# Expert results scattered to token order by GpSimd, one bank for the first expert layer, and the experts in one block inside the attention loop

## The chip, the core and the metric

The program runs on one core of one Trainium2 chip. The time is device microseconds of one execution. Besides the time there is a profiled execution, of which the trace keeps each instruction's start and duration on TensorE (PE, with its weight loads as PEld), VectorE (DVE), ScalarE (ACT), GpSimd (POOL) and SyncE (SP, which issues DMAs).

## The reference

All arrays are float32. `x` is 2 x 2048 x 128, which is 4096 tokens. The layer norm of `x` goes into two branches, and both are added to `x`:

```
xn  = layernorm(x)
out = x + attention(xn) + experts(xn)

attention: qkv = xn @ w_attn.T, 16 heads of 8, chunks of 64 tokens, rope on q and k
           p = softmax(q k^T / sqrt(8)) inside each chunk, y = p v, out = y @ w_proj.T
experts:   logits = xn @ gate_w + gate_b, the best 2 of 8 experts, softmax over the two
           out = sum over those two of weight * (gelu(xn @ w1[e] + b1[e]) @ w2[e] + b2[e])
```

The hidden layer of an expert has 512 columns.

## The kernel before

The 4096 tokens are 32 tiles of 128 rows. The kernel writes out one instruction order per engine by hand; engines meet by counting semaphores only, and each engine works through its own list strictly in that order.

**Attention** is a software pipeline over iterations `n`. For one tile: q and k of a pair of tiles (L481, every second iteration), rope on VectorE (L900, L901, L906, L918), masked copies of k on ScalarE (L614), scores into `s_ps` (L467, in two halves), maximum and subtraction on VectorE (L924, L931), the exponential in place on ScalarE (L640), eight transposes on TensorE (L496), a copy of them from PSUM on ScalarE (L631), products with v and the row sums into `y_ps` (L510, L516), reciprocal and product on VectorE (L893, L911), the projection (L524) and its addition to `acc` (L887).

**Routing** runs on VectorE in the first iterations. It gives every (token, choice) a slot, so that each of 71 slot tiles of 128 rows belongs to one expert. GpSimd then scatters the rows of `xn`, with the weight in a further column, into `slot_rows` in DRAM by 64 indirect DMAs (L383).

**Experts** run over the 71 slot tiles, in steps `n`. TensorE transposes tile `n` (L534), makes the first layer of tile `n-1` (L544, four matrix products) and the second layer of tile `n-2` (L555, four products that accumulate). Between them VectorE copies the transposed rows to `xsT` (L967), ScalarE applies Gelu four times (L649), VectorE adds the second bias into `ys` (L975) and copies the weights of the tile's expert into `wl` (L957), and ScalarE multiplies by the slot's weight (L662, with the weight fetched by L656). SyncE loads two slot tiles at a time (L325) and stores two results at a time to `slot_results` (L329). The first layer has two PSUM banks for tiles in turn (`hidden_bank`), so tile `n` is written while Gelu still reads tile `n-1`.

**Order of the stages** (`everything`): attention of the first 16 tiles, with the first 12 expert steps mixed into the last five iterations; the expert steps alone; the last steps mixed into the first iterations of the second 16 tiles; then attention of these, during which GpSimd gathers the results back into token order by 64 indirect DMAs (L409), two for each tile, and VectorE adds them to `acc` (L948). Both need all of `slot_results` to be written first.

Of the kernel before, what the change touches and what calls it, by code (L numbers as in the profile page):

```python
# [30 lines left out]
HALF = TILES // 2  # L31
# [15 lines left out]
ROW = C + 1  # L47
# [10 lines left out]
K_ALL = K_SUM + GRP + GRP // 2  # L58
# [6 lines left out]
def constants():  # L65
# [16 lines left out]
    for r in range(2):  # L82
        k[CHUNK * r:CHUNK * (r + 1), K_SUM + GRP // 2 + HD * r:K_SUM + GRP // 2 + HD * (r + 1)] = 1.0
    return k


def build(nc, x, w_attn, w_proj, gate_w, gate_b, w1, b1, w2, b2, consts, out):
    with ExitStack() as ctx:  # L88
# [3 lines left out]
        def sem(name):  # L92
# [3 lines left out]
        yg_dram = nc.dram_tensor("slot_results", [SLOT_TILES * P, C], F32).ap()  # L96
# [99 lines left out]
        zeroed, second_weights = sem("zeroed"), sem("second_weights")  # L196
        scattered = [sem(f"scattered{h}") for h in range(2)]
# [4 lines left out]
        v_done, vbd_ready, s_done, max_done, sub_done, exp_done = (  # L202
            sem("v_done"), sem("vbd_ready"), sem("s_done"), sem("max_done"), sem("sub_done"), sem("exp_done"))
# [4 lines left out]
        xs_in = [sem(f"xs_in{b}") for b in range(2)]  # L208
        xsT_done, xsT_ready, wl_ready = sem("xsT_done"), sem("xsT_ready"), sem("wl_ready")
        slot_w_ready, biased = sem("slot_w_ready"), sem("biased")  # L210
        h_done, hT_ready, yy_done, ys_ready = (
            sem("h_done"), sem("hT_ready"), sem("yy_done"), sem("ys_ready"))
        ys_out = [sem(f"ys_out{b}") for b in range(2)]

        gathered = [sem(f"gathered{b}") for b in range(2)]
# [8 lines left out]
        PAIR = 16 * 2 * TOP_K  # L224

        def at(n, k):
            return isinstance(n, int) and n == k

        def everything(eng, attention, experts, second_attention, between):

            for k in range(-2, HALF):
                attention(k, lambda s: 0 <= k - s < HALF)
                between(k)
            k = 0
            for i, share in enumerate(HEAD_SHARES):
                attention(HALF + i, lambda s: 0 <= HALF + i - s < HALF)
                for k in range(k, k + share):
                    experts(k, k % RING, lambda s: 0 <= k - s < SLOT_TILES)  # L240
                k += 1
            for k in range(EXPERTS_HEAD, SLOT_TILES - EXPERTS_TAIL):
                experts(k, k % RING, lambda s: 0 <= k - s < SLOT_TILES)
            k = SLOT_TILES - EXPERTS_TAIL
            for i in range(-2, TILES - HALF + LAG):
                if 0 <= i + 2 < len(TAIL_SHARES):
                    for k in range(k, k + TAIL_SHARES[i + 2]):
                        experts(k, k % RING, lambda s: 0 <= k - s < SLOT_TILES)
                    k += TAIL_SHARES[i + 2] > 0
                second_attention(HALF + i, lambda s: HALF <= HALF + i - s < TILES)  # L250

        def wait_from(eng, semaphore, value):

            if not isinstance(value, int) or value > 0:
                eng.wait_ge(semaphore, value)

        RING = 4
        LAG, EXPERTS_LAG = 5, 3
        EXPERTS_HEAD = 12
        EXPERTS_TAIL = 7  # L260
        HEAD_SHARES = (1, 2, 2, 2, 5)
        TAIL_SHARES = (3, 3, 2, 1, 1, 0, 0)


        EARLY = 8
        assert len(HEAD_SHARES) == LAG and sum(HEAD_SHARES) == EXPERTS_HEAD >= EARLY + EXPERTS_LAG
        assert sum(TAIL_SHARES) == EXPERTS_TAIL + EXPERTS_LAG and EARLY > sum(HEAD_SHARES[:-1])

        def early(n, s):

            return isinstance(n, int) and n - s < EARLY

        def row_bank(n):
            return qk_ps if early(n, 0) else m_ps

        def hidden_bank(n, a, f):

            if early(n, 1):
                return s_ps[:, 8 * a + 2 * f:8 * a + 2 * f + 2, :].rearrange("p a c -> p (a c)")
            return t_ps[:, 4 * a + f, :]  # L280

        def result_bank(n):
            return v_ps if early(n, 2) else y_ps
# [5 lines left out]
        def _(sp):  # L289
# [70 lines left out]
        def _(pool):  # L360
# [36 lines left out]
            for b in range(2):  # L397
                pool.wait_ge(ys_out[b], 16 * (SLOT_PAIRS // 2))
# [612 lines left out]
```

## Time and profile before

| what | value |
|---|---|
| time, median of 3 runs | 396.36 us (396.14 to 399.52) |
| the profiled execution: time / span of its instructions | 399.16 / 397.3 us |
| busy share of the span: PE, DVE, ACT, POOL | 81%, 73%, 61%, 34% |
| mean granted TensorE clock | 0.902 of full speed |

The span runs from the first to the last instruction of the profiled execution; 1.86 us of that execution's time lie around it. The profiled execution was 2.80 us slower than the median, so times in the trace are compared with 399.16, and a difference found there is added to 396.36.

### The profile page before, as it was taken

What the parts mean: (1) busy time and instruction counts of PE and PEld (TensorE: products, weight loads), DVE (VectorE), ACT (ScalarE), POOL (GpSimd) and SP (SyncE); (2) the same over time, 40 slices, a digit from 0 to 9 for tenths busy, and PEclk for the clock granted to TensorE, in tenths of its full rate; (3) what the DMA queues carried; (4) which work ended last, traced back from release to release, by engine and by line L of the source; (5) the groups of instructions that cost most, each with busy time, mean ns of one, the idle gap of its engine ahead of it and who ended that gap; (6) DMA issues with size and microseconds to landing.
All of it is one profiled execution on the core that took longest, in us unless ns stands there. A gap on an engine that the chain in (4) does not pass through costs nothing. (4 is left out here: it accounts for less than half of the span.)

```text
span 397.3 us, 10728 instructions
## 1 busy us (share of the span) xinstructions
PE 320.7 (81%) x3808; PEld 262.5 (66%) x3808; DVE 289.9 (73%) x618; ACT 241.7 (61%) x719; POOL 133.7 (34%) x147
## 2 busy tenths in 40 slices
PE   0865499888896086999999999999968997798882
PEld 0853256555554076999999999999944675555561
DVE  5877798999997045666666666666765799999895
ACT  3811346677675044677787887878665566656660
POOL 3500047777777500000000000000004777777740
PEclk9995559999999559999999999999997789989896
DMA  8999951111111101122222222222201123223321
GB/s 234 213 184 145 322 155 54 57 55 51 52 55 57 56 12 28 54 66 70 70 65 69 75 75 66 68 70 71 63 29 33 50 68 79 73 71 81 82 68 54
DMA packets 48705, 32.80 MB, mean 83 GB/s; under 512 B 4080, under 2 KB 45456, under 8 KB 48656
## 3 DMA queue, kind: packets, MB, share of 16 engines
q1 hardware_dynamic: 44560, 23.72, 25.7%
q0 software_dynamic: 4096, 8.43, 7.4%
q8 instruction: 31, 0.51, 0.6%
q14 instruction: 18, 0.15, 0.1%
HBM read 16.40 MB, written 15.73 MB: 81 GB/s over the span
## 5 line engine op out<-in xcount | busy, mean ns | idle before, releaser
L409 POOL DMA_INDIRECT sb_xn<-slot_results,sb_pos x32 | 30.9, 966 | 175.5 <-DMA slot_results<-sb_ys 166.1
L649 ACT ACTIVATE sb_hT<-t_ps,sb_wl 128x128 f32<-128x128 f32 x252 | 71.8, 368 | 27.0 <-PE t_ps L544 27.0
L383 POOL DMA_INDIRECT slot_rows<-sb_xn,sb_pos x64 | 62.1, 971 | 53.8 <-DVE sb_late L843 34.7
L957 DVE COPY sb_wl<-sb_expert_weights 128x1156 f32 x71 | 54.2, 763 | 27.0 <-issue 27.0
L467 PE MATMUL s_ps<-sb_km,sb_rot 32*64 32x256 f32 x512 | 47.6, 443 | 29.6 <-DVE sb_probs L931 29.4
L555 PE MATMUL y_ps<-sb_wl,sb_hT 128*128 128x128 f32 x504 | 66.8, 276 | 1.2 <-DVE sb_ys L975 0.6
L544 PE MATMUL t_ps<-sb_xsT,sb_wl 128*128 128x128 f32 x504 | 66.8, 276 | 0.1
L555 PEld LDWEIGHTS y_ps<-sb_wl,sb_hT 128*128 128x128 f32 x504 | 61.4, 192 | 1.8 <-issue 0.9
L544 PEld LDWEIGHTS t_ps<-sb_xsT,sb_wl 128*128 128x128 f32 x504 | 61.2, 192 | 0.4 <-DVE sb_xsT L967 0.3
L631 ACT COPY sb_probsT<-t_ps 128x1024 f32<-128x1024 f32 x32 | 32.4, 1013 | 30.0 <-PE t_ps L496 30.0
L640 ACT ACTIVATE sb_probs<-sb_probs 128x1024 f32<-128x1024 f32 x32 | 33.8, 1056 | 20.3 <-DVE sb_probs L931 20.3
L467 PEld LDWEIGHTS s_ps<-sb_km,sb_rot 32*64 32x64 f32 x512 | 15.1, 142 | 42.1 <-issue 26.8
L614 ACT ACTIVATE sb_km<-sb_rot,sb_consts 128x256 f32<-128x256 f32 x64 | 28.7, 499 | 22.1 <-DVE sb_rot L918 22.1
L496 PEld LDWEIGHTS t_ps<-sb_consts,sb_probs 128*128 128x128 f32 x256 | 31.8, 156 | 15.2 <-issue 13.8
L924 DVE TENSOR_REDUCE sb_mx<-s_ps 128x16 f32<-128x1024 f32 x32 | 39.0, 1219 | 3.5 <-PE s_ps L467 3.3
L496 PE MATMUL t_ps<-sb_consts,sb_probs 128*128 128x128 f32 x256 | 40.1, 307 | 1.2 <-ACT sb_probs L640 1.2
L931 DVE TENSOR_TENSOR sb_probs<-s_ps,sb_mx 128x1024 f32<-128x1024 f32 x32 | 39.0, 1220 | 0.6
L409 POOL DMA_INDIRECT sb_got<-slot_results,sb_pos x32 | 31.3, 979 | 9.8 <-issue 9.8
L628 ACT COPY sb_vbd<-v_ps 64x64 f32<-64x64 f32 x128 | 26.3, 206 | 12.9 <-PE v_ps L486 11.7
L975 DVE TENSOR_TENSOR sb_ys<-y_ps,sb_wl 128x128 f32<-128x128 f32 x63 | 18.4, 291 | 19.1 <-PE y_ps L555 16.0
L893 DVE RECIPROCAL sb_rsum<-y_ps 128x128 f32<-128x128 f32 x32 | 30.4, 951 | 2.4 <-PE y_ps L516 2.4
L662 ACT ACTIVATE sb_ys<-sb_ys,sb_slot_w 128x128 f32<-128x128 f32 x71 | 30.2, 425 | 0.0
(104 smaller groups left out, 449.1 us busy)
## 6 DMA issues: line engine op xcount, KB each, us to landing
slot_rows<-sb_zeros SPq DMA_DIRECT2D x1, 4644.0 KB, 32.9
sb_xs<-slot_rows SPq DMA_DIRECT2D x36, 129.0 KB, 2.2
slot_results<-sb_ys SPq DMA_DIRECT2D x35, 128.0 KB, 1.8
sb_expert_weights<-in_L_ffn_w SPq DMA_DIRECT2D x1, 2048.0 KB, 36.3
sb_expert_weights<-in_L_ffn_w SPq DMA_DIRECT2D x8, 256.0 KB, 5.8
out<-sb_acc SPq DMA_DIRECT2D x16, 128.0 KB
sb_acc<-in_L_attn_x SPq DMA_DIRECT2D x3, 384.0 KB, 5.9
slot_rows<-sb_xn,sb_pos POOLq DMA_INDIRECT x64, 2.3
```

What stands on the lines that cost most here:

```text
L383: pool.indirect_dma_start(xg_dram, bass.IndirectOffsetOnAxis(ap=pos[:, k, t:t + 1], axis=0), xn[:, t, :], None).then_inc(scattered[h], 16)
L409: pool.indirect_dma_start(got[k][:, t, :], None, yg_dram, bass.IndirectOffsetOnAxis(ap=pos[:, k, t:t + 1], axis=0)).then_inc(gathered[m % ...
L467: mm = pe.matmul(s_ps[cs, NJ * g:NJ * (g + 1), :], rot[gs, m // 2 % 2, 0, ks], km[gs, m // 2 % 2, :, ks], start=True, stop=True)
L496: mm = pe.transpose(t_ps[:, s, :], pr[:, b, 2 * s:2 * s + 2, :].rearrange("p h k -> p (h k)"), ident)
L544: mm = pe.matmul(hidden_bank(n, a, f), wl[:, (u - 1) % RING, f * P:(f + 1) * P], xsT[:, a, :], start=True, stop=True)
L555: mm = pe.matmul(result_bank(n)[:, 0, :], hT[:, b, f, :], wl[:, (u - 2) % RING, W_2 + f * C:W_2 + (f + 1) * C], start=(f == 0), stop=(f == ...
L631: act.copy(pT[:, b, :, :], t_ps[:, :, :]).then_inc(pT_ready, 1)
L640: act.activation(pr[:, a, :, :], pr[:, a, :, :], ACT.Exp, scale=SCALE).then_inc(exp_done, 1)
L649: ins = act.activation(hT[:, a, f, :], hidden_bank(n, a, f), ACT.Gelu, bias=wl[:, (u - 1) % RING, W_B1 + f:W_B1 + f + 1])
L924: dve.tensor_reduce(mx[:, :], s_ps[:, :, :], AX.X, ALU.max).then_inc(max_done, 1)
L931: dve.tensor_tensor(pr[:, a, :, :], s_ps[:, :, :], mx[:, :].rearrange("p (h a) -> p h a", a=1).to_broadcast([P, NJ * NG, CHUNK]), ALU.subt ...
L957: dve.tensor_copy(wl[:, u:u + 1, :], wall[:, bass.ds(e, 1), :]).then_inc(wl_ready, 1)
```

## The change

Four things change together.

- **Results.** The slot rows get one more column, the integer position of the result (`choice * 4096 + token`); unused slots hold a number that is out of range. After the second bias GpSimd multiplies `ys` by the slot's weight and scatters the 128 rows by an indirect DMA straight into `token_results`, in token order; rows out of range are dropped. ScalarE's L656 and L662, SyncE's stores L329 and the 64 gathers L409 are gone. SyncE reads `token_results` by ten plain DMAs when all is scattered, and VectorE adds in five groups (8, 8, 8, 4, 4 tiles) at the end of the last five iterations.
- **Exponential.** The in-place exponential is gone; TensorE transposes what L931 wrote, and ScalarE applies the exponential while it copies the transposes out of PSUM.
- **Banks.** The first expert layer has one bank, `m_ps`; the second layer shares `v_ps` with v and the projection; the transposes share `y_ps` with the attention products.
- **Order.** Attention is one loop over 32 tiles, in four parts per iteration. All 73 expert steps (71 and a lag of two) stand as one block behind the last part of iteration 18. Inside a step TensorE now does first layer, second layer, transpose. On VectorE the maximum and subtraction come before the reciprocal.

```diff
+        def everything(attention, experts, between):
+            done = 0
+            for n in range(-2, TILES + LAG):
+                for part in range(4):
+                    attention(n, part, lambda s: 0 <= n - s < TILES)
+                    due = expert_steps_due(n, part)
+                    for k in range(done, due):
+                        experts(k, lambda s: 0 <= k - s < SLOT_TILES)
+                    done = due
+                between(n)
...
+LAG, EXPERTS_LAG = 4, 2
+EXPERTS_AT = 18
+GROUPS = (0, 8, 16, 24, 28, TILES)
+def expert_steps_due(n, part):
+    steps = SLOT_TILES + EXPERTS_LAG
+    return steps if (n, part) >= (EXPERTS_AT, 3) else 0
```

GpSimd, behind its scatters of the rows:

```diff
-            for t in range(TILES):
-                m = t // 2
-                if t % 2 == 0 and m >= 2:
-                    pool.wait_ge(gathered[m % 2], PAIR * (m // 2))
-                for k in range(TOP_K):
-                    pool.indirect_dma_start(got[k][:, t, :], None, yg_dram,
-                                            bass.IndirectOffsetOnAxis(ap=pos[:, k, t:t + 1], axis=0)).then_inc(gathered[m % 2], 16)
+            for m in range(SLOT_TILES):
+                u, w = m % XS_RING, m % RING
+                pool.wait_ge(biased, m + 1)
+                pool.tensor_scalar(ys[:, w, :], ys[:, w, :], xs[:, u, WCOL:ICOL], None, ALU.mult).then_inc(scaled, 1)
+                pool.wait_ge(scaled, m + 1)
+                pool.indirect_dma_start(y_dram, bass.IndirectOffsetOnAxis(ap=xs[:, u, ICOL:ROW].bitcast(I32), axis=0),
+                                        ys[:, w, :], None, bounds_check=TOP_K * TOKENS - 1,
+                                        oob_is_err=False).then_inc(res_out[w], 16)
```

One expert step on TensorE (`bank_is_read` waits for whoever last reads the shared bank):

```diff
+            def experts(n, has):
                 if has(1):
+                    m = n - 1
                     pe.wait_ge(xsT_ready, n)
                     pe.wait_ge(wl_ready, n)
-                    wait_from(pe, hT_ready, n - 2)
+                    wait_from(pe, hT_ready, n - 1)
                     for f in range(FC):
-                        mm = pe.matmul(hidden_bank(n, a, f), wl[:, (u - 1) % RING, f * P:(f + 1) * P], xsT[:, a, :],
+                        mm = pe.matmul(m_ps[:, f, :], wl[:, m % RING, f * P:(f + 1) * P], xsT[:, m % 2, :],
                                        start=True, stop=True)
                     mm.then_inc(h_done, 1)
                 if has(2):
+                    m = n - 2
                     pe.wait_ge(hT_ready, n - 1)
+                    bank_is_read("v")
                     for f in range(FC):
...
                     mm.then_inc(yy_done, 1)
+                    shared_by["v"] = (biased, n - 1)
+                if has(0):
+                    q = n // 2
+                    pe.wait_ge(xs_in[q % (XS_RING // 2)], 16 * (q // (XS_RING // 2) + 1))
+                    bank_is_read("y")
+                    pe.transpose(y_ps[:, 2, :], xs[:, n % XS_RING, 0:C], ident).then_inc(xsT_done, 1)
+                    shared_by["y"] = (xsT_ready, n + 1)
```

The exponential on ScalarE, and the additions of the results on VectorE:

```diff
-                    act.copy(pT[:, b, :, :], t_ps[:, :, :]).then_inc(pT_ready, 1)
+                    act.activation(pT[:, b, :, :], t_ps[:, :, :], ACT.Exp, scale=SCALE).then_inc(pT_ready, 1)
...
-                    act.activation(pr[:, a, :, :], pr[:, a, :, :], ACT.Exp, scale=SCALE).then_inc(exp_done, 1)
...
+            def combine(g):
+                ts = slice(GROUPS[g], GROUPS[g + 1])
+                dve.wait_ge(got_in[g], 32)
+                dve.wait_ge(acc_done, GROUPS[g + 1])
+                dve.tensor_tensor(acc[:, ts, :], acc[:, ts, :], got[0][:, ts, :], ALU.add).then_inc(part_done, 1)
+                dve.wait_ge(part_done, g + 1)
+                dve.tensor_tensor(acc[:, ts, :], acc[:, ts, :], got[1][:, ts, :], ALU.add).then_inc(tile_done, 1)
```

TensorE's list for one expert step in the steady stretch, first before, then after (`xs` are slot rows, `hT` the Gelu outputs; brackets name the semaphores that a row waits for):

```order
L534 MATMUL m_ps<-sb_consts,sb_xs 128x128 [waits xsT_ready,xs_in1]
L544 MATMUL t_ps<-sb_xsT,sb_wl 128x128 [waits hT_ready,wl_ready,xsT_ready]
L544 MATMUL t_ps<-sb_xsT,sb_wl 128x128 x3
L555 MATMUL y_ps<-sb_wl,sb_hT 128x128 [waits biased,hT_ready]
L555 MATMUL y_ps<-sb_wl,sb_hT 128x128 x3
```

```order
L505 MATMUL m_ps<-sb_xsT,sb_wl 128x128 [waits hT_ready,wl_ready,xsT_ready]
L505 MATMUL m_ps<-sb_xsT,sb_wl 128x128 x3
L514 MATMUL v_ps<-sb_wl,sb_hT 128x128 [waits biased,hT_ready]
L514 MATMUL v_ps<-sb_wl,sb_hT 128x128 x3
L523 MATMUL y_ps<-sb_consts,sb_xs 128x128 [waits xsT_ready,xs_in1]
```

The transpose has moved from the front of a step to its end, so its next reader, the first layer of the same tile, follows directly. On VectorE the rows of an expert step keep their order, bias into `ys`, copy to `xsT`, weights into `wl`:

```order
L884 TENSOR_TENSOR sb_ys<-v_ps,sb_wl 128x128 [waits res_out0,yy_done]
L888 COPY sb_xsT<-y_ps 128x128 [waits xsT_done]
L866 TENSOR_LOAD sb_eid
L866 ISA x2
L869 ISA [waits biased]
L869 COPY sb_wl<-sb_expert_weights 128x1156
```

So the copy to `xsT` stands behind a row that waits for the second layer of this step (`yy_done`), and the transposed rows that it copies are now needed by the very next row of TensorE. For VectorE's list of one attention iteration with rope products, first before, then after:

```order
L887 TENSOR_TENSOR sb_acc<-sb_acc,m_ps 128x128 [waits o_done]
L893 RECIPROCAL sb_rsum<-y_ps 128x128 [waits y_done]
L900 TENSOR_TENSOR sb_rope_products<-qk_ps,sb_rope_table 128x512 [waits rot_done,qk_done]
L901 TENSOR_TENSOR sb_rope_products<-qk_ps,sb_rope_table 128x512
L911 TENSOR_TENSOR sb_yT<-y_ps,sb_rsum 128x128 [waits o_done,rsum_done]
L924 TENSOR_REDUCE sb_mx<-s_ps 128x16 [waits sub_done,s_done]
L931 TENSOR_TENSOR sb_probs<-s_ps,sb_mx 128x1024 [waits t_done,max_done]
```

```order
L821 TENSOR_TENSOR sb_rope_products<-qk_ps,sb_rope_table 128x512 [waits rot_done,qk_done]
L822 TENSOR_TENSOR sb_rope_products<-qk_ps,sb_rope_table 128x512
L834 TENSOR_REDUCE sb_mx<-s_ps 128x16 [waits sub_done,s_done]
L838 TENSOR_TENSOR sb_probs<-s_ps,sb_mx 128x1024 [waits t_done,max_done]
L846 RECIPROCAL sb_rsum<-y_ps 128x128 [waits yT_ready,y_done]
L850 TENSOR_TENSOR sb_acc<-sb_acc,v_ps 128x128 [waits o_done]
L856 TENSOR_TENSOR sb_yT<-y_ps,sb_rsum 128x128 [waits o_done,rsum_done]
```

The same seven rows stand in both; reciprocal, addition and product have moved behind the subtraction.

## Rows read from the trace of the kernel before

**Rows 1.** The chain that ended last: start us, us, what.
```profile
301.95 0.98 POOL sb_xn L409
...
394.47 0.43 DVE sb_acc L948
```
**Rows 2.** Busy time by stretch: PE, PEld, DVE, ACT, POOL, clock, DMA.
```profile
61.80:126.70 64.90, 56.18 (x995) 37.81 (x994) 59.57 (x89) 44.85 (x98) 49.57 (x53) 1.00 0.17 54
126.70:139.70 13.00, 0.02 (x1) 0.05 (x2) 0.23 (x1) 0.65 (x1) 7.05 (x8) 0.57 0.21 61
...
165.20:279.50 114.30, 112.50 (x999) 111.42 (x998) 73.35 (x177) 89.00 (x352) 0.00 (x0) 1.00 0.25 70
...
298.30:382.70 84.40, 73.14 (x1078) 48.65 (x1081) 72.99 (x119) 52.70 (x117) 61.55 (x64) 0.88 0.26 68
```
**Rows 3.** Timeline of two attention iterations: start us, us, engine, line.
```profile
69.24 1.22 DVE L931 TENSOR_TENSOR sb_probs<-s_ps,sb_mx 128x1024 f32<-128x1024 f32 x1
...
70.61 0.66 PE L467 MATMUL s_ps<-sb_km,sb_rot 32*64 32x256 f32 x8 [0.76 <-DVE sb_probs L931]
71.20 1.13 PE L481 MATMUL qk_ps<-sb_xnT,sb_wqk 128*128 128x256 f32 x4
...
72.37 0.69 DVE L900 TENSOR_TENSOR sb_rope_products<-qk_ps,sb_rope_table 128x512 f32<-128x512 f32 x1 [0.84 <-PE qk_ps L481]
...
75.02 1.22 DVE L931 TENSOR_TENSOR sb_probs<-s_ps,sb_mx 128x1024 f32<-128x1024 f32 x1
...
81.28 0.66 PE L467 MATMUL s_ps<-sb_km,sb_rot 32*64 32x256 f32 x8 [0.75 <-DVE sb_probs L931]
```
**Rows 4.** Timeline of one expert step in the steady stretch.
```profile
165.33 1.06 PE L544 MATMUL s_ps<-sb_xsT,sb_wl 128*128 128x128 f32 x8
...
166.22 1.06 PE L555 MATMUL v_ps<-sb_wl,sb_hT 128*128 128x128 f32 x8
166.28 0.76 DVE L957 COPY sb_wl<-sb_expert_weights 128x1156 f32 x1 [0.38 <-issue]
166.42 1.14 ACT L649 ACTIVATE sb_hT<-s_ps,sb_wl 128x128 f32<-128x128 f32 x4 [0.38 <-PE s_ps L544]
...
167.22 1.06 PE L544 MATMUL t_ps<-sb_xsT,sb_wl 128*128 128x128 f32 x8
167.31 0.29 DVE L975 TENSOR_TENSOR sb_ys<-v_ps,sb_wl 128x128 f32<-128x128 f32 x1 [0.27 <-PE v_ps L555]
...
167.52 0.28 DVE L967 COPY sb_xsT<-m_ps 128x128 f32<-128x128 f32 x1
```
**Rows 5.** Timeline where TensorE waits for the copy, then for Gelu.
```profile
288.67 0.28 DVE L967 COPY sb_xsT<-m_ps 128x128 f32<-128x128 f32 x1
...
289.01 1.16 PE L544 MATMUL t_ps<-sb_xsT,sb_wl 128*128 128x128 f32 x8
289.61 1.12 ACT L649 ACTIVATE sb_hT<-t_ps,sb_wl 128x128 f32<-128x128 f32 x4
...
290.78 1.16 PE L555 MATMUL y_ps<-sb_wl,sb_hT 128*128 128x128 f32 x8 [0.60 <-ACT sb_hT L649]
```
**Rows 6.** TensorE's timeline at both ends of the expert stage.
```profile
145.87 1.92 PE L544 MATMUL s_ps<-sb_xsT,sb_wl 128*128 128x128 f32 x8
...
293.62 1.41 PE L467 MATMUL s_ps<-sb_km,sb_rot 32*64 32x256 f32 x16
```
**Rows 7.** GpSimd's groups: busy us, mean ns, idle before.
```profile
L383 POOL DMA_INDIRECT slot_rows<-sb_xn,sb_pos x64 | 62.1, 971 | 53.8 <-DVE sb_late L843 34.7 <-issue 18.6 <-POOL sb_xn L391 0.6
...
L370 POOL TENSOR_TENSOR sb_mshift<-sb_nmean,sb_rstd 128x6 f32<-128x6 f32 x3 | 0.6, 197 | 0.2
...
L391 POOL COPY sb_xn<-sb_wt 128x16 f32<-128x16 f32 x2 | 0.5, 226 | 0.0
```
**Rows 8.** Timeline of a weight copy beside a scatter.
```profile
126.00 1.05 POOL L383 DMA_INDIRECT slot_rows<-sb_xn,sb_pos  x1 [0.30 <-issue]
126.18 0.75 DVE L957 COPY sb_wl<-sb_expert_weights 128x1156 f32 x1
```

More of the change, by code:

```diff
@@ L83, in constants @@
         k[CHUNK * r:CHUNK * (r + 1), K_SUM + GRP // 2 + HD * r:K_SUM + GRP // 2 + HD * (r + 1)] = 1.0
+    for c in range(TOP_K):
+        k[:, K_TOKEN + c * TILES:K_TOKEN + (c + 1) * TILES] = c * TOKENS + np.arange(TILES)[None, :] * P + row[:, None]
     return k
@@ L252, in wait_from @@
         def wait_from(eng, semaphore, value):
-            if not isinstance(value, int) or value > 0:
+            if value > 0:
                 eng.wait_ge(semaphore, value)
[L257 to L267, printed above, removed]
@@ L380, in scatter @@
             def scatter(k, h):
-                for t in range(h * HALF, (h + 1) * HALF):
+                for t in range(h * TILES // 2, (h + 1) * TILES // 2):
                     pool.indirect_dma_start(xg_dram, bass.IndirectOffsetOnAxis(ap=pos[:, k, t:t + 1], axis=0),
@@ L453, in route_counts, with bank_is_read @@
                     pe.wait_ge(route, ROUTE_READ)
-            def attention(n, has):
-                b, a = n % 2, 1 - n % 2
-                def scores(groups):
-                    m = n - 1
-                    here = P * (m % 2)
-                    for g in groups:
-                        gs = slice(GRP * g, GRP * (g + 1))
+            shared_by = {"v": (wT_copied, 0), "y": (wT_copied, 0)}
+            def bank_is_read(bank):
+                semaphore, value = shared_by[bank]
+                wait_from(pe, semaphore, value)
@@ new lines, in scores @@
+            def scores(m, groups):
+                here = P * (m % 2)
+                for g in groups:
+                    gs = slice(GRP * g, GRP * (g + 1))
+                    for c in range(2):
+                        cs = slice(CHUNK * c, CHUNK * (c + 1))
+                        ks = slice(here + CHUNK * c, here + CHUNK * (c + 1))
+                        mm = pe.matmul(s_ps[cs, NJ * g:NJ * (g + 1), :], rot[gs, m // 2 % 2, 0, ks], km[gs, m // 2 % 2, :, ks],
+                                       start=True, stop=True)
+                return mm
@@ L476, in attention @@
-                if n % 2 == 0 and has(-2):
-                    pair = (n + 2) // 2
-                    wait_from(pe, prod_done, pair)
-                    for s in range(2):
-                        mm = pe.matmul(qk2_ps[:, s, :], wqk[:, s, :], xnT[:, 2 * pair * P:2 * (pair + 1) * P], start=True, stop=True)
-                    mm.then_inc(qk_done, 1)
-                if has(2):
-                    wait_from(pe, vbd_ready, n - 2)
-                    pe.matmul(v_ps[:, 0, :], xnT[:, (n - 2) * P:(n - 1) * P], wv[:, :], start=True, stop=True).then_inc(v_done, 1)
@@ new lines, in route_some @@
+            def route_some(n, part):
+                for k in range(SHARES[n + 2] * part // 4, SHARES[n + 2] * (part + 1) // 4):
+                    next(the_routing, None)
+            def combine(g):
+                ts = slice(GROUPS[g], GROUPS[g + 1])
+                dve.wait_ge(got_in[g], 32)
[3 more added lines that the diff above has]
+                dve.tensor_tensor(acc[:, ts, :], acc[:, ts, :], got[1][:, ts, :], ALU.add).then_inc(tile_done, 1)
@@ L980, in experts_between, with experts @@
+            def experts(n, has):
+                if n == 0:
                     dve.wait_ge(wall_in, 16 * (E + 2))
```

444 lines of the change are left out of this document (179 added, 265 removed).

## The prediction

> **What bounds the kernel now.** I read the chain of waits first. From 301.95 to 382 us it runs on GpSimd alone: 64 gathers one behind the other, then VectorE's last additions, which end at 394.47 + 0.43 = 394.90 us [rows 1]. That reads as if removing the gathers were worth 80 us. The busy time by stretch says otherwise: in those 84.4 us VectorE is busy for 72.99 and TensorE for 73.14 [rows 2], so attention itself would take nearly as long with no gather at all. I then cut the span into stages and took the limit of each. In the first attention stage VectorE is busy for 59.57 of 64.90 us; then comes a hole of 13 us in which three engines wait for the row scatters; in the steady expert stage TensorE is busy for 112.50 of 114.30 us [rows 2]. What the change does to the length of one expert step, 71 times over, outweighs the rest, so I read the step row by row.
>
> **The expert step.** Before, a step is as long as TensorE's own work: first layer at 165.33, next first layer at 167.22, 1.89 us [rows 4]. The copy to `xsT` of a tile is made a whole second layer ahead of its use, and Gelu has a bank of its own, so no wait shows. After, two loops close that were open.
>
> The first goes through VectorE. The first layer of tile m cannot start before `xsT` of m is copied. On VectorE that copy stands behind the second bias of tile m-2, which waits for the second layer of m-2, which stands on TensorE behind the first layer of m-1, which itself waited for the copy before. Going round: copy's end to the first product 0.06 us (288.67 + 0.28 to 289.01) [rows 5]; first layer to second layer 0.89 us when weights are loaded ahead (165.33 to 166.22) [rows 4], and 0.10 more when it starts from a wait, since its group then lasts 1.16 instead of 1.06 [rows 5]; second layer to bias 1.09 us (166.22 to 167.31), bias to copy 0.21, the copy 0.28 [rows 4]. The sum is 0.06 + 0.99 + 1.09 + 0.21 + 0.28 = 2.63 us.
>
> The second goes through the single bank: first layer to Gelu 1.09 + 0.10, four Gelus 1.14, Gelu to the next product 0.05 (289.61 + 1.12 to 290.78) [rows 4, 5], 2.38 us. It fits inside the first, so the one bank alone is not what ends last.
>
> VectorE's weight copy begins 1.04 us before the bias and lasts 0.76 [rows 4]; it ends before the second layer's result is there and stays hidden. ScalarE loses L656 and L662 and has only Gelu, 1.14 of 2.63; that gain lies beside the loop and brings nothing. The slot loads run up to eight tiles ahead on SyncE; eight steps are 21 us, and their waits (bias, scaling, scatter, then the load) are each a few us, so I cost them at nothing.
>
> **GpSimd's step.** A tile costs it one scaling of 128x128 elements, a wait for its own semaphore, and one indirect DMA. The DMA is 0.97 us, with 0.30 us before the next instruction [rows 7, 8]. The scaling is not in the trace. From below it is 0.23 us (a copy of 16 columns), from above 1.81 (the same copy scaled by its columns); I take 0.55, because 6 columns take 0.197 and 16 take 0.226 [rows 7], so 2.9 ns per column on a fixed part of 0.18, and with two semaphore waits of about 0.14 each 2.1 us in all. That lies under 2.63 and is hidden behind the loop above, with 0.5 us in hand. Where the scaling is 1.1 us or more, the cover is gone and GpSimd sets the step.
>
> A weight copy ran beside a scatter once: the scatter took 1.05 instead of 0.97 us, the copy 0.75, as alone [rows 7, 8]. The Trainium skill (GPSIMD Engine Reference, 8. Key points) says that GpSimd shares its SBUF interfaces with VectorE and that the two contend when VectorE is in a two-port mode or has two SBUF inputs. By that rule the scaling could be held for a whole weight copy, which is the first rival below; the row, with 0.08 us, bears it out weakly for a DMA, and no row shows it for arithmetic.
>
> **Attention.** The exponential leaves ScalarE's list (1.06 us per tile), but neither VectorE nor TensorE waited for it. What sets a pair of iterations is this: subtraction to scores 1.37 us (69.24 to 70.61), scores to q and k 0.59, these to rope 1.17 (71.20 to 72.37), rope to the next subtraction 2.65 (72.37 to 75.02), and then the odd iteration, 81.28 - 1.37 - 75.02 = 4.89; 10.67 in all [rows 3]. VectorE idles 0.84 in it, while q and k are made. After, the reciprocal, the addition and the product follow the subtraction instead, but TensorE's scores still wait for the subtraction, and rope still waits for q and k: 1.37 + 0.59 + 1.17. Behind rope the product is gone, so 2.65 - 0.2 = 2.45; the odd iteration gains that product, and the shuffle now stands directly before the addition that reads it, some 0.1 to 0.2 more: 5.1. The sum is 10.7; I take the same 10.67. The bound from below is VectorE without idling, 10.67 - 0.84 = 9.83.
>
> **The sum, stage by stage.** Up to the first layer of the first tile: iteration 6 starts at 70.61 [rows 3] and iteration 18 six pairs later, at 70.61 + 6 x 10.67 = 134.6. Its product on VectorE comes 6.4 us later (4.2 to the subtraction, 2.2 to the product); the weights of tile 0 (0.2, then 0.38 and 0.76 as in [rows 4]), the copy of its rows and the step to TensorE (0.35) give 142.7, against 145.87 before [rows 6]: -3.2, with three more attention iterations done. The scatters are over at 139 and the hole of 13 us is filled.
>
> Expert block: 70 steps of 2.63 and, for the last tile, 2.38 + 0.99 to the end of its second layer: 187.5, so attention resumes at 330.2. Before, from 145.87 to 293.62, 147.75 us [rows 6], which held four attention iterations too. This stage is +39.8.
>
> Rest of attention: iteration 19 alone 4.6 (no rope wait at its head), 20 to 27 four pairs, 42.7, then 28 and 29 in 10.67. From iteration 30 VectorE has three maxima with subtraction (2.4 each), five times reciprocal, addition and product (1.3), and ten group additions: six of 1024 columns and four of 512, by L931's 1.22 and L900's 0.69 [rows 3] 7.3 + 2.8; with 3.4 us of waiting for TensorE and a started chain that is 27.1. Sum 85.1 us, against 394.90 - 293.62 = 101.3: -16.2. The ten loads of `token_results` have some 60 us between the block and the first group addition and cost nothing.
>
> Altogether -3.2 + 39.8 - 16.2 = +20.4 us. The profiled execution becomes 399.16 + 20.4; on the median, 2.80 us lower, 396.36 + 20.4 = 416.8 us. Some 1% (4 us) is what a measurement of this kernel can tell from no change.
>
> **Rivals.**
> - *GpSimd sets the step.* If the scaling has to wait out one weight copy per tile, its step is 2.1 + 0.76 = 2.9 us, 71 x 0.27 = 19 us more: 436. For it: the scaling's price, which no row shows. Against it: 0.5 us in hand, and a scatter that stretched by 0.08 us only beside a weight copy.
> - *The clock falls in the expert block.* TensorE would work 2.15 of 2.63 us, 82%, with a gap in each step. It held 1.00 at 87% busy (61.8 to 126.7) and stood at 0.88 in the late attention stage, with rows at 87% that themselves include slow ones [rows 2]. A product group at 1.2 GHz lasts 1.92 instead of 1.06 (145.87) [rows 6], so a step there would be 2.63 + 2 x 0.86 = 4.35. With a quarter of the time at that level, as 0.88 means, 71 tiles take 71 / (0.75/2.63 + 0.25/4.35) = 207 instead of 187: 437.
> - *Only the single bank counts.* If the copy to `xsT` did not stand in the loop, the step would be 2.38: 417 - 71 x 0.25 = 399, no change. Against it: the order of VectorE's list.
> - *Not slower: TensorE stays the bound.* The place is the same loop; if handing over between TensorE, VectorE and ScalarE cost less than the rows show, the step would be TensorE's own 0.99 + 0.89 + 0.27 = 2.15 and the time 417 - 71 x 0.48 = 383. It decides from a step of 2.34 down (20.4 / 71 = 0.29 under 2.63). Against it: both loops, 2.63 and 2.38, are over that, and each is made of durations that repeat.
> - *The reordering frees VectorE in attention,* to 9.83 per pair: 11 pairs x 0.84 = 9 us less, 408.
>
> **How the numbers follow.** Forecast 0.50; GpSimd 0.15; clock 0.15; only the bank 0.08; VectorE freed 0.06; not slower 0.06. Faster by over 1% is the case of 383 alone, 0.06; within 1% is the case of 399, 0.08; the others, 0.86, are slower. The range reaches from 399 to 440: it holds the bank's case, the freed one, and both slow rivals, and leaves out the fast one and a scaling near its upper bound.
>
> **What would show it.** In the steady expert stretch TensorE's first layers should stand 2.6 us apart, each waiting for VectorE's copy to `xsT`, with Gelu long done; an interval of 2.4 with ScalarE as the releaser means the bank, 2.9 or more with waits for `res_out` or `scaled` means GpSimd, and a granted clock under 1.00 means the third rival. Iterations of attention should stay at 10.7 per pair, ScalarE's exponential at about 1.05 us, and no engine should wait for the loads of the results. If the steps stand at 2.2 or less the prediction is wrong in its main term.

## Result: 6% slower, and the profile after

The changed kernel takes 423.75 us (median of 4 runs, 422.53 to 424.51), the kernel before 397.94 in the same comparison: 1.063 times as long, 95% interval 1.0532 to 1.0728. The forecast of 416.8 us was 7 us short, in the right direction and within its range. The profiled execution took 424.51 us, its span is 422.7 (before 397.3), the mean granted clock 0.938.

First the timeline of one expert step in the steady stretch; columns as in [rows 4].

```profile
201.16 1.16 PE L505 MATMUL m_ps<-sb_xsT,sb_wl 128*128 128x128 f32 x8 [0.47 <-DVE sb_xsT L888]
...
202.16 1.06 PE L514 MATMUL v_ps<-sb_wl,sb_hT 128*128 128x128 f32 x8
202.36 1.14 ACT L589 ACTIVATE sb_hT<-m_ps,sb_wl 128x128 f32<-128x128 f32 x4 [1.49 <-PE m_ps L505]
202.39 1.03 POOL L367 DMA_INDIRECT token_results<-sb_ys,sb_xs  x1 [0.77 <-POOL sb_ys L365]
...
203.25 0.29 DVE L884 TENSOR_TENSOR sb_ys<-v_ps,sb_wl 128x128 f32<-128x128 f32 x1 [1.01 <-PE v_ps L514]
203.46 0.28 DVE L888 COPY sb_xsT<-y_ps 128x128 f32<-128x128 f32 x1
203.65 0.60 POOL L365 TENSOR_SCALAR sb_ys<-sb_ys,sb_xs 128x128 f32<-128x128 f32 x1 [0.23 <-DVE sb_ys L884]
...
203.80 1.16 PE L505 MATMUL m_ps<-sb_xsT,sb_wl 128*128 128x128 f32 x8 [0.47 <-DVE sb_xsT L888]
```

From first layer to first layer 2.64 us, against 1.89 in [rows 4]. Read it as a loop: from the first layer 1.00 to the second layer, 1.09 to the bias, 0.21 to the copy, 0.34 to the next first layer. VectorE waits 1.01 us for TensorE and TensorE 0.47 for VectorE; Gelu ends at 203.50, 0.30 ahead of the first layer that needs its bank. GpSimd goes through scaling, a wait for its own semaphore and the scatter, and waits for VectorE for only 0.23 us.

The waits between 160 and 320 us (in total, times, longest) show that this is every step: 61 of 61 first layers wait for the copy, none for Gelu.

```profile
ACT sb_hT L589 <- PE m_ps L505: 90.8, 61, 1.5
DVE sb_ys L884 <- PE v_ps L514: 57.3, 61, 1.0
POOL token_results L367 <- POOL sb_ys L365: 45.7, 59, 0.8
...
PE m_ps L505 <- DVE sb_xsT L888: 28.8, 61, 0.5
```

The ends of the stages, which answer to [rows 6] and [rows 1], from the timelines of TensorE and VectorE:

```profile
142.26 0.33 PE L523 MATMUL y_ps<-sb_consts,sb_xs 128*128 128x128 f32 x1 [2.15 <-DMA sb_xs<-slot_rows]
143.60 1.16 PE L505 MATMUL m_ps<-sb_xsT,sb_wl 128*128 128x128 f32 x8 [1.01 <-DVE sb_xsT L888]
...
146.09 2.04 PE L505 MATMUL m_ps<-sb_xsT,sb_wl 128*128 128x128 f32 x8 [1.22 <-ACT sb_hT L589]
...
333.77 0.66 PE L430 MATMUL s_ps<-sb_km,sb_rot 32*64 32x256 f32 x8
...
419.30 0.69 DVE L804 TENSOR_TENSOR sb_acc<-sb_acc,sb_got 128x512 f32<-128x512 f32 x1
```

Up to the first layer 143.60 - 145.87 = -2.27; the block 190.17 against 147.75, +42.42; from there to the last addition 86.22 against 101.28, -15.06; behind it 2.71 instead of 2.40. Together +25.4 us, the difference of the spans.

Busy time by stretch, columns as in [rows 2], for the first three steps and the rest of the block:

```profile
143.60:153.80 10.20, 8.13 (x44) 7.28 (x44) 3.43 (x8) 3.43 (x12) 1.82 (x3) 0.67 0.03 9
153.80:333.77 179.97, 147.87 (x1164) 131.69 (x1164) 87.46 (x202) 77.76 (x272) 114.22 (x136) 1.00 0.17 48
```

TensorE is busy for 82% of the block at a granted clock of 1.00; only at its start is the clock 0.67, and there the first layer's group lasts 2.04 us, as at the 1.2 GHz level in [rows 6] (1.92).

GpSimd's groups (busy us, mean ns, idle before) answer to [rows 7]:

```profile
L367 POOL DMA_INDIRECT token_results<-sb_ys,sb_xs x71 | 73.9, 1040 | 56.6 <-POOL sb_ys L365 53.5 <-issue 3.1
...
L365 POOL TENSOR_SCALAR sb_ys<-sb_ys,sb_xs 128x128 f32<-128x128 f32 x71 | 45.7, 644 | 24.0 <-DVE sb_ys L884 22.7
```

Attention has kept its length. A pair of iterations, from the scores behind one subtraction to those two iterations on, is 81.15 - 70.53 = 10.62 us ([rows 3] give 10.67):

```profile
70.53 0.66 PE L430 MATMUL s_ps<-sb_km,sb_rot 32*64 32x256 f32 x8 [0.57 <-DVE sb_probs L838]
...
81.15 0.66 PE L430 MATMUL s_ps<-sb_km,sb_rot 32*64 32x256 f32 x8 [0.57 <-DVE sb_probs L838]
```

### The profile page after: what moved, and what is told of

Its sections match the earlier page's. It is cut to its first block and busy times, and to the rows that moved or that the text cites. A ratio compares the mean times of both kernels' runs of the same rounds, so it can differ in the third digit from the quotient of the medians.

```text
span 422.7 us, 10170 instructions
## 1 busy us (share of the span) xinstructions
PE 332.3 (79%) x3808; PEld 260.3 (62%) x3808; DVE 290.3 (69%) x597; ACT 182.3 (43%) x545; POOL 192.2 (45%) x228
## 5 line engine op out<-in xcount | busy, mean ns | idle before, releaser
L589 ACT ACTIVATE sb_hT<-m_ps,sb_wl 128x128 f32<-128x128 f32 x284 | 81.2, 369 | 110.3 <-PE m_ps L505 110.3
L505 PE MATMUL m_ps<-sb_xsT,sb_wl 128*128 128x128 f32 x568 | 83.8, 292 | 34.7 <-DVE sb_xsT L888 33.5
L505 PEld LDWEIGHTS m_ps<-sb_xsT,sb_wl 128*128 128x128 f32 x568 | 70.2, 195 | 51.6 <-DVE sb_xsT L888 51.6
L367 POOL DMA_INDIRECT token_results<-sb_ys,sb_xs x71 | 73.9, 1040 | 56.6 <-POOL sb_ys L365 53.5
L514 PE MATMUL v_ps<-sb_wl,sb_hT 128*128 128x128 f32 x568 | 76.0, 277 | 0.5 <-DVE sb_ys L884 0.5
L514 PEld LDWEIGHTS v_ps<-sb_wl,sb_hT 128*128 128x128 f32 x568 | 70.0, 194 | 0.6 <-ACT sb_hT L589 0.6
L365 POOL TENSOR_SCALAR sb_ys<-sb_ys,sb_xs 128x128 f32<-128x128 f32 x71 | 45.7, 644 | 24.0 <-DVE sb_ys L884 22.7
L574 ACT ACTIVATE sb_probsT<-t_ps 128x1024 f32<-128x1024 f32 x32 | 32.8, 1024 | 27.0 <-PE t_ps L465 26.9
L480 PE MATMUL y_ps<-sb_probsT,sb_vbd 128*32 128x64 f32 x1024 | 22.6, 234 | 1.1 <-DVE sb_yT L856 1.1
L486 PE MATMUL y_ps<-sb_probsT,sb_consts 128*32 128x128 f32 x512 | 21.7, 291 | 0.0
```

What stands on the lines that cost most here:

```text
L365: pool.tensor_scalar(ys[:, w, :], ys[:, w, :], xs[:, u, WCOL:ICOL], None, ALU.mult).then_inc(scaled, 1)
L367: pool.indirect_dma_start(y_dram, bass.IndirectOffsetOnAxis(ap=xs[:, u, ICOL:ROW].bitcast(I32), axis=0), ys[:, w, :], None, bounds_check=T ...
L505: mm = pe.matmul(m_ps[:, f, :], wl[:, m % RING, f * P:(f + 1) * P], xsT[:, m % 2, :], start=True, stop=True)
L514: mm = pe.matmul(v_ps[:, 1, :], hT[:, m % 2, f, :], wl[:, m % RING, W_2 + f * C:W_2 + (f + 1) * C], start=(f == 0), stop=(f == FC - 1))
L589: ins = act.activation(hT[:, m % 2, f, :], m_ps[:, f, :], ACT.Gelu, bias=wl[:, m % RING, W_B1 + f:W_B1 + f + 1])
```

## Experiments

**Theory:** the loop through VectorE's copy to `xsT` sets the step. **Rivals:** the single bank sets it; GpSimd sets it. Each run changes the changed kernel, the last one in the table the kernel before; two more runs, on the exponential and the place of the block, stand behind the table's runs. Ratios are to the kernel before, with 95% intervals. "Copy first" means that TensorE's transpose and VectorE's copy of it stand at the front of a step; the ring is the set of slot-row buffers (`XS_RING`, 8 where nothing is said).

| run | copy first | banks | scaling on | step, us | median, us | ratio |
|---|---|---|---|---|---|---|
| changed kernel | no | 1 | GpSimd | 2.64 | 423.75 | 1.063 [1.0532, 1.0728] |
| transpose first | yes | 1 | GpSimd | 2.67 | 425.41 | 1.0667 [1.0603, 1.0731] |
| two banks | no | 2 | GpSimd | 2.64 | 421.95 | 1.0589 [1.0534, 1.0643] |
| both | yes | 2 | GpSimd | 2.8 | 427.74 | 1.0714 [1.065, 1.0777] |
| both, ring of 16 | yes | 2 | GpSimd | 2.84 | 435.85 | 1.094 [1.0866, 1.1014] |
| scaling moved only | no | 1 | ScalarE | 2.63 | 425.34 | 1.0692 [1.0644, 1.0741] |
| first, scaling moved | yes | 1 | ScalarE | 2.45 | 411.92 | 1.0366 [1.0309, 1.0422] |
| all three (ring of 16) | yes | 2 | ScalarE | 1.90 | 375.19 | 0.9423 [0.9373, 0.9473] |
| before, one bank | - | 1 | ScalarE | 2.46 | 433.76 | 1.0869 [1.0772, 1.0966] |

**Transpose first.**

```diff
 TensorE:  if has(0): transpose of tile n            # moved to the front of the step
           if has(1): first layer of tile n - 1
           if has(2): second layer of tile n - 2
 VectorE:  if has(0):
               dve.wait_ge(xsT_done, n + 1)
+              wait_from(dve, h_done, n - 1)
               dve.tensor_copy(xsT[:, n % 2, :], y_ps[:, 2, :])     # moved to the front
               copy_weights(n)
```

> The changed kernel with another order within one expert step, nothing else: TensorE transposes slot tile n at the start of the step, ahead of the first layer of tile n-1 and the second layer of tile n-2, and VectorE copies the transposed tile first, ahead of the weight copy and the bias. One bank for the first layer stays. Theory (the loop through VectorE's copy of the transposed tile sets the 2.635 us step): that copy now runs beside the 1 us first layer of another tile, so the step falls until the next limit takes over, the Gelu loop of the single bank (2.38) or GpSimd's chain of scaling, wait and scatter (0.60 + 0.77 + 1.03 = 2.40): 71 steps x 0.23 us = about 16 us less, 407 us, between 404 and 412. Rival, the single bank sets the step already: 2.63 stays, 424 us. Rival, GpSimd sets it: 2.63 stays, 424 us.

425.41 us, no gain: the theory's 407 missed, and the time is that of the rivals. Where nothing else waits the step is indeed 2.45 us (first layers at 201.04, 203.50, 205.95), but between 160 and 320 us 14 transposes wait for slot rows, which cannot be loaded before GpSimd has scattered. GpSimd's groups there, and the wait:

```profile
L367 POOL DMA_INDIRECT token_results<-sb_ys,sb_xs x60 | 67.5, 1125 | 48.0 <-POOL sb_ys L365 44.9 <-issue 3.1
...
L365 POOL TENSOR_SCALAR sb_ys<-sb_ys,sb_xs 128x128 f32<-128x128 f32 x60 | 43.3, 722 | 2.8
...
L503 PE MATMUL y_ps<-sb_consts,sb_xs 128*128 128x128 f32 x61 | 17.5, 287 | 14.7 <-DMA sb_xs<-slot_rows 14.7
```

Busy or waiting for its own scaling, GpSimd fills the 160 us (67.5 + 48.0 + 43.3 + 2.8 = 161.6, with what hangs over the ends): 60 tiles, 2.67 us each. So the 2.40 reckoned for it was too low. Where GpSimd never waits for another engine and nothing of its own is lengthened, its scalings stand 2.46 us apart (210.94 and 213.40). On the mean scaling and scatter have become longer, 722 and 1125 ns against 644 and 1040, since both now meet VectorE's weight copy more often (last section).

**Two banks.**

```diff
-                    wait_from(pe, hT_ready, n - 1)
+                    wait_from(pe, hT_ready, n - 2)
+                    if m == 1:
+                        pe.wait_ge(pT_ready, EXPERTS_AT - 1)
-                        mm = pe.matmul(m_ps[:, f, :], ...
+                        mm = pe.matmul((t_ps if m % 2 else m_ps)[:, f, :], ...
```

> The changed kernel with two banks for the first expert layer again (odd slot tiles in a bank that attention's transposes leave idle during the block), the wait of the first layer on the Gelu one tile later, nothing else. Theory (loop through VectorE's copy): the waits for Gelu are not what TensorE waits for, the step stays 2.63 us and the time 424 us within 2 us. Rival, the single bank sets the step: it falls to GpSimd's 2.40 us, 407 us. Rival, GpSimd sets it: no change, 424 us; this run does not tell the theory from this rival, the one with the transpose first does.

421.95 us; its interval overlaps that of the changed kernel. The timeline has the same 2.64 us and the same wait for the copy, so the bank does not set the step:

```profile
200.55 1.16 PE L507 MATMUL t_ps<-sb_xsT,sb_wl 128*128 128x128 f32 x8 [0.47 <-DVE sb_xsT L890]
...
203.19 1.16 PE L507 MATMUL m_ps<-sb_xsT,sb_wl 128*128 128x128 f32 x8 [0.47 <-DVE sb_xsT L890]
```

**Both, and then with a longer ring** (`XS_RING` 16 instead of 8).

> The changed kernel with both edits: transpose and its copy first, and two banks. Theory: with the copy hidden and the Gelu loop open, TensorE alone would need some 1.9 us a step, so GpSimd's chain sets the step: 2.40 us, 407 us, the same as with the transpose first alone to within 3 us. Rival, GpSimd's 0.77 us wait ahead of the scatter is only the slack of a free engine: the step falls to about 1.9 to 2.1 us, 375 to 387 us.

> The kernel with the transpose first and two banks (scaling on GpSimd, 427.7 us), with a ring of 16 slot rows instead of 8, nothing else. In that kernel TensorE waited for slot loads, which wait for the scatters that free the ring. Theory, GpSimd's throughput of scaling, wait and scatter (2.6 to 2.8 us a step) is the limit, and the loads only pass it on: the longer ring moves the same wait to VectorE's bias, which waits for the ring of results: 425 to 429 us. Rival, the delay from scatter to load is the limit, and the ring hides it: the step falls towards 1.9 to 2.4 us, 375 to 410 us.

The first gave 427.74 us, 20 more than expected; the second 435.85, 7 more than the upper end of its theory and far from its rival. Both theories missed the time; the two rivals missed it by more. The longer ring takes the waits for slot rows away (36.2 us of TensorE in the 160 us of the first run), and VectorE's bias waits for the ring of results (the four buffers of `ys`) instead, 49.3 us in 55 waits; that part is as the theory had it, and GpSimd's throughput is the limit. Its groups in the second run between 160 and 320 us:

```profile
L871 DVE COPY sb_wl<-sb_expert_weights 128x1156 f32 x57 | 60.5, 1061 | 22.4 <-issue 22.4
L367 POOL DMA_INDIRECT token_results<-sb_ys,sb_xs x56 | 58.0, 1036 | 44.9 <-POOL sb_ys L365 41.8 <-issue 3.1
L365 POOL TENSOR_SCALAR sb_ys<-sb_ys,sb_xs 128x128 f32<-128x128 f32 x57 | 55.6, 976 | 2.7
```

The scaling takes 976 ns and the weight copy 1061, against 600 and 760 in the step shown for the changed kernel. VectorE's timeline, with two of its weight copies:

```profile
252.43 0.29 DVE L889 TENSOR_TENSOR sb_ys<-v_ps,sb_wl 128x128 f32<-128x128 f32 x1 [1.02 <-DMA token_results<-sb_ys,sb_xs]
...
253.30 0.96 DVE L871 COPY sb_wl<-sb_expert_weights 128x1156 f32 x1 [0.37 <-issue]
...
255.93 1.17 DVE L871 COPY sb_wl<-sb_expert_weights 128x1156 f32 x1 [0.38 <-issue]
```

And GpSimd's timeline of the same steps, where the scalings begin while those copies run:

```profile
252.66 1.02 POOL L367 DMA_INDIRECT token_results<-sb_ys,sb_xs  x1 [0.78 <-POOL sb_ys L365]
253.73 1.00 POOL L365 TENSOR_SCALAR sb_ys<-sb_ys,sb_xs 128x128 f32<-128x128 f32 x1
255.50 1.02 POOL L367 DMA_INDIRECT token_results<-sb_ys,sb_xs  x1 [0.77 <-POOL sb_ys L365]
256.56 1.01 POOL L365 TENSOR_SCALAR sb_ys<-sb_ys,sb_xs 128x128 f32<-128x128 f32 x1
```

GpSimd's step is 0.98 + 0.77 + 1.04 + 0.05 (from scatter to scaling) = 2.84 us, with no other idling. VectorE's bias is now released by a scatter that has landed, and its weight copy starts 0.87 us behind the bias (252.43 and 253.30), so it falls at much the same place of GpSimd's step each time. That the longer ring is 8 us slower for this reason is read from these rows; no run varied that place alone.

**Scaling moved to ScalarE, nothing else.**

```diff
 GpSimd:
-                pool.wait_ge(biased, m + 1)
-                pool.tensor_scalar(ys[:, w, :], ys[:, w, :], xs[:, u, WCOL:ICOL], None, ALU.mult).then_inc(scaled, 1)
 ScalarE, behind Gelu (EXPERTS_LAG = 3):
+                if has(3):
+                    m = n - 3
+                    act.wait_ge(biased, m + 1)
+                    act.activation(ys[:, m % RING, :], ys[:, m % RING, :], ACT.Copy,
+                                   scale=xs[:, m % XS_RING, WCOL:ICOL]).then_inc(scaled, 1)
```

> The changed kernel, with only the scaling by the routing weight moved from GpSimd to ScalarE (behind Gelu, one slot tile later); the order within the step and the single bank stay. With the transpose first, GpSimd turned out to be busy or waiting on itself all the time (1.13 scaling and scatter issue included, 2.6 to 2.7 us a step, longer than the 2.40 reckoned), so two theories are left. Theory, two limits of about the same size stand one behind the other, the loop through VectorE's copy (2.635) and GpSimd's chain (2.62 to 2.7 when it runs freely): relieving GpSimd alone gives nothing, the step stays 2.63 us and the time 421 to 425 us. Rival, GpSimd alone sets the step of the changed kernel: it falls to the single bank's 2.40 to 2.45 us, 408 to 411 us.

425.34 us, the theory of two limits. GpSimd now waits for ScalarE 84.9 us of the 160, and the step has not moved:

```profile
200.09 1.16 PE L503 MATMUL m_ps<-sb_xsT,sb_wl 128*128 128x128 f32 x8 [0.47 <-DVE sb_xsT L892]
...
202.72 1.16 PE L503 MATMUL m_ps<-sb_xsT,sb_wl 128*128 128x128 f32 x8 [0.47 <-DVE sb_xsT L892]
```

**Transpose first and scaling moved.**

> The changed kernel with the transpose and its copy first and the scaling on ScalarE, but still one bank for the first layer. Theory of the two limits: both are gone, and the single bank's Gelu loop is left, seen as 2.45 us between undisturbed steps of the run with the transpose first: 424 - 71 x 0.185 = 411 us, between 407 and 414. Rival, the bank costs nothing even then: about 374 us as with both banks. Rival, a loop of VectorE remains: 424 us.

411.92 us, as expected: with both limits gone TensorE waits for Gelu in nearly every step (64 times in the 160 us), and the single bank's loop sets the step, 2.45 us.

```profile
201.60 1.13 PE L510 MATMUL m_ps<-sb_xsT,sb_wl 128*128 128x128 f32 x8 [0.32 <-ACT sb_hT L587]
...
204.05 1.13 PE L510 MATMUL m_ps<-sb_xsT,sb_wl 128*128 128x128 f32 x8 [0.32 <-ACT sb_hT L587]
```

**All three, with a ring of 16.**

> Both edits, and the scaling by the routing weight moved from GpSimd to ScalarE, behind Gelu and one slot tile later; GpSimd only issues the scatters (1.03 us each); the ring of slot rows has 16 places instead of 8, so that the later scatters hold up no load. Theory: ScalarE has room (1.14 us of Gelu and about 0.3 us for the scaling in a step), TensorE sets the step as in the kernel before, 1.89 to 1.95 us: 424 - 71 x 0.70 = 374 us, between 370 and 382, faster than the kernel before too (398 us). Rival, GpSimd is bound by the scatter itself (issue and wait about 1.8 us) or the scattered rows by the queue: 2.1 to 2.4 us, 387 to 407 us. Rival, the stage is bound elsewhere (slot loads, VectorE): a step over 2.4 us.

375.19 us, faster than both kernels, where the theory had 374. The ring is a fourth edit here; added to the two edits above it brought no gain (427.74 to 435.85), and all three with a ring of 8 were not run. TensorE stands without a gap again:

```profile
200.67 1.06 PE L512 MATMUL m_ps<-sb_xsT,sb_wl 128*128 128x128 f32 x8
...
201.57 1.06 PE L521 MATMUL v_ps<-sb_wl,sb_hT 128*128 128x128 f32 x8
...
202.57 1.06 PE L512 MATMUL t_ps<-sb_xsT,sb_wl 128*128 128x128 f32 x8
```

**The kernel before with one bank.**

```diff
-                return s_ps[:, 8 * a + 2 * f:8 * a + 2 * f + 2, :].rearrange("p a c -> p (a c)")
-            return t_ps[:, 4 * a + f, :]
+                return s_ps[:, 2 * f:2 * f + 2, :].rearrange("p a c -> p (a c)")
+            return t_ps[:, f, :]
-                    wait_from(pe, hT_ready, n - 2)
+                    wait_from(pe, hT_ready, n - 1)
```

> The kernel before with one edit of the change alone: the first expert layer has one bank, and waits for Gelu of the tile just ahead. Theory: TensorE's 1.89 us step becomes the loop of first layer, wake-up, Gelu, wake-up, 2.38 to 2.45 us, so that 71 steps take 35 to 40 us longer: 398 + 35 to 40 = 433 to 438 us. Rival, part of it is hidden, since the scaling on ScalarE and the short groups of steps between attention tiles lie in its gaps: 415 to 425 us. Rival, one bank costs nothing: 398 us.

433.76 us (432.41 to 441.72), as the theory had it. The one bank alone makes the kernel before slower than the whole change does:

```profile
230.28 1.13 PE L544 MATMUL t_ps<-sb_xsT,sb_wl 128*128 128x128 f32 x8 [0.32 <-ACT sb_hT L649]
...
232.74 1.13 PE L544 MATMUL t_ps<-sb_xsT,sb_wl 128*128 128x128 f32 x8 [0.32 <-ACT sb_hT L649]
```

**Exponential in place.**

```diff
+                    act.copy(pT[:, b, :, :], t_ps[:, :, :]).then_inc(pT_ready, 1)
-                    act.activation(pT[:, b, :, :], t_ps[:, :, :], ACT.Exp, scale=SCALE).then_inc(pT_ready, 1)
+                if part == 2 and has(1):
+                    act.wait_ge(sub_done, n)
+                    act.activation(pr[:, 1 - b, :, :], pr[:, 1 - b, :, :], ACT.Exp, scale=SCALE).then_inc(exp_done, 1)
```

> The changed kernel with the exponential back at its old place: ScalarE writes it over the scores behind VectorE's subtraction, TensorE's transposes wait for it, and ScalarE copies the transposed scores in a second pass. Theory (an attention pair is set by VectorE's chain, 10.62 us, in which ScalarE does not stand): no change, 424 us within 1.5 us, though ScalarE is some 35 us busier. Rival, the moved exponential shortened the way from the subtraction to the product: up to 1 us a tile, 32 us, 440 to 456 us.

425.14 us (422.75 to 425.66), ratio 1.0684 [1.0643, 1.0724]: no change that the runs can tell from noise. ScalarE has 32 more instructions of 1057 ns, and a pair of attention is still 80.72 - 70.10 = 10.62 us.

```profile
L577 ACT ACTIVATE sb_probs<-sb_probs 128x1024 f32<-128x1024 f32 x32 | 33.8, 1057 | 33.5 <-DVE sb_probs L841 33.4
```

**The block one pair later** (`EXPERTS_AT = 20` instead of 18).

> The changed kernel with the block of experts one pair of tiles later in attention, nothing else. In the changed kernel TensorE waits 2.15 us for the first slot rows at the start of the block, and the first three steps then take 10.2 us instead of 7.9 with half of TensorE's clock granted there. Theory: the wait is gone, and the low clock behind it too: 4.4 us less, 419 to 420 us. Rival, the low clock comes from the change of work and not from the wait: about 2 us less, 421 to 422 us. Rival, all of it is only shifted: 424 us.

424.21 us (422.63 to 424.88), ratio 1.0669 [1.063, 1.0707]: my theory missed, and the time is that of the rival in which all of it is only shifted. No slot row is waited for, yet the transpose waits 1.79 us for VectorE and the low clock is there again:

```profile
152.22 0.30 PE L523 MATMUL y_ps<-sb_consts,sb_xs 128*128 128x128 f32 x1 [1.79 <-DVE sb_yT L856]
153.91 1.16 PE L505 MATMUL m_ps<-sb_xsT,sb_wl 128*128 128x128 f32 x8 [1.39 <-DVE sb_xsT L888]
...
156.39 2.05 PE L505 MATMUL m_ps<-sb_xsT,sb_wl 128*128 128x128 f32 x8 [1.21 <-ACT sb_hT L589]
```

The first three steps take 164.06 - 153.91 = 10.15 us, as in the changed kernel. So they belong to the passage from attention to experts, whose waits are there whether slot rows are late or not; which of them lowers the clock stays open.

## Why the prediction was right, and where it was off

**The step through VectorE's copy,** 2.63 us: measured 2.64, term by term (1.00 for 0.99, 1.09, 0.21, 0.34 for 0.28 + 0.06). That it sets the step is shown by two runs together: relieving GpSimd or the bank alone moves nothing and leaves the wait for the copy in every step, while opening the loop with GpSimd relieved gives 2.45.

**The bank's loop,** 2.38: measured 2.45. It was right that it lies inside the first loop. In the changed kernel it costs nothing, being covered; with VectorE's loop open and GpSimd relieved it costs 37 us (411.92 against 375.19, where the ring differs too), in the kernel before 35. The term that was short is the last: from Gelu's end to the next product 0.14 us (203.91 to 204.05 in the run with the transpose first and the scaling moved) where I took 0.05.

**GpSimd's step is the term that was mis-sized.** I put it at 2.1 us with 0.5 in hand. The scaling was near (0.60 for 0.55) and the scatter too (1.03 for 0.97). But the wait between scaling and scatter is 0.77 where I took 0.28 for two waits, a figure that no row stood behind, and the 0.30 behind a scatter is only 0.05 here. Run freely and undisturbed, GpSimd's step is 2.46, as seen with the transpose first; that leaves 0.18 in hand, and none as soon as the weight copy meets scaling or scatter. It did not move the forecast, since VectorE's loop still ended later; it hid what an edit to that loop would have brought.

**The first rival's mechanism exists.** I priced it at 2.9 us a step and 436 us; with VectorE's loop and the bank open and the longer ring it measured 2.84 and 435.85. That these numbers agree is luck: it is another kernel, and 2.84 is 2.46 and a hold of 0.38, not 2.1 and 0.76. In the changed kernel itself the scaling is mostly not held, 644 ns on the mean against 976. The Trainium skill (GPSIMD Engine Reference, 8. Key points), with its shared SBUF interfaces, names the two engines that get in each other's way, and the trace agrees: 0.60 becomes 1.00 and 0.76 becomes up to 1.29 us. I had held one row of a scatter, +0.08 us, against it. That row was too mild even for scatters: with the transpose first they last up to 1.60 us instead of 1.02, where a weight copy began just ahead (copy at 241.42, scatter at 241.48).

**The clock** stayed at 1.00 in the block behind its third step, with TensorE 82% busy; that rival fell. Its trace in the block is the start: three steps in 10.18 us instead of 7.9, +2.3, which the sum did not have. The second of them, 146.09 to 150.44, is at a granted clock of 0.50 and takes 4.35 us, as the rival priced a step at the low level. With the late start (143.60 for 142.7, +0.9, behind a wait of 2.15 us for the first slot rows that the sum put at nothing), the attention behind the block (86.2 for 85.1, +1.1), the end (+0.3) and 0.4 more in the rest of the block that makes the +5.0 us by which the span's +25.4 passes the +20.4. Of the other 2 us of the miss, 1.6 are the kernel before, whose median is 397.94 in this comparison and was 396.36 when I forecast.

**Attention** kept its 10.62 us a pair. One pair behind the block takes 11.52 (first products of q and k at 349.35 and 360.87), 0.90 more and most of the +1.1; the granted clock is 0.66 from 356 to 361, and why it fell there stays open. The moved exponential is worth nothing that the runs can tell. The loads of `token_results` cost nothing either: the first is issued at 340.21, the first addition that needs one starts at 403.67, and no addition waits for a load. In the account above the stages outside the block are 17 us shorter (-2.27, -15.06 and +0.31), though they do not hold the same iterations before and after; which part of the change brings that was not run by itself. Once the step is TensorE's own again the kernel is at 375.19, some 23 us under the kernel before.

## What to carry to other kernels

A step in which the transposed operand is copied just ahead of its use closes a loop over two engines; go round it with the trace's own durations, then find the loops that lie just inside it, since opening the longest alone only shows the next. Here three loops, 2.64, 2.46 to 2.84 and 2.45 us, stood one in another over 1.90 us of work. Opening one brought nothing, opening VectorE's and GpSimd's 12 us, and all three (with the longer ring) 49. An engine that looks covered by 0.2 us is not covered if its duration depends on where another engine's work falls.

## What the runs showed of the hardware

GpSimd's scatter and scaling (128x128 float32, factor from SBUF) and VectorE's weight copy (128x1156 float32, SBUF to SBUF) hold each other up. Besides the two copies of 0.96 and 1.17 us in the run with the ring of 16, take one of 1.29 in the changed kernel, from the timelines of VectorE and GpSimd:

```profile
317.33 1.29 DVE L869 COPY sb_wl<-sb_expert_weights 128x1156 f32 x1 [0.37 <-issue]
...
317.02 1.03 POOL L367 DMA_INDIRECT token_results<-sb_ys,sb_xs  x1 [0.77 <-POOL sb_ys L365]
318.09 0.99 POOL L365 TENSOR_SCALAR sb_ys<-sb_ys,sb_xs 128x128 f32<-128x128 f32 x1
```

Beside the scaling alone it looks as if the copy, which began first, were held up by what came behind it. But a scatter was already running each time, by 0.64, 0.43 and 0.31 us, and each copy ends 1.60 us behind that scatter's start, however early it began. A run with no scaling on GpSimd (all three, ring of 16) shows the scatter to be enough: there a copy that begins 0.70 us into a scatter takes 0.87 us and ends 1.57 behind the scatter's start.

```profile
250.83 0.98 POOL L365 DMA_INDIRECT token_results<-sb_ys,sb_xs  x1 [0.30 <-issue]
...
251.53 0.87 DVE L875 COPY sb_wl<-sb_expert_weights 128x1156 f32 x1 [0.37 <-issue]
```

So the scatter holds the copy, and the copy then holds the scaling: in the three cases the scaling lasts 0.99 to 1.01 us instead of 0.60 and ends 0.46 to 0.47 behind the copy's end. The other way round, a copy that began first keeps its 0.76 us and holds a scatter; with the transpose first one lasts 1.28 us instead of 1.02:

```profile
206.77 0.76 DVE L869 COPY sb_wl<-sb_expert_weights 128x1156 f32 x1 [0.73 <-issue]
...
207.15 1.28 POOL L367 DMA_INDIRECT token_results<-sb_ys,sb_xs  x1 [0.77 <-POOL sb_ys L365]
```

With the scaling on ScalarE and the transpose first the copies take 0.76 us on the mean again, and the scatters 1.18, since most of them begin 0.45 us behind a copy.

The Trainium skill (SBUF — State Buffer, SBUF: two separate sides) describes the shared pair as a lock that whichever starts first holds for its whole instruction. The order in these rows agrees: scatter before copy, copy before scaling. The whole recorded span does not: a copy of 0.76 us that ends 1.60 behind a scatter's start would have been let in 0.84 behind it, while the scatter's row lasts 1.02; and in the step shown for the changed kernel the copy begins 0.13 us before the scaling's recorded end (204.12 against 203.65 + 0.60) with neither any longer. Whether the hold is shorter than the instruction or GpSimd's recorded times are rough, these rows don't tell.
